# Graph stack on one core: the second layer's split tiles turned by DMA instead of TensorE, s and d gathered in one PSUM bank, feature rows padded

**Profiler page.** The page is one execution under the profiler, slowest core; times in us unless marked ns, Lnnn a source line. Parts: engine busy times, 40 slices in busy tenths (PEclk is TensorE's granted clock), DMA queues, the critical chain, the costliest instruction groups (busy, mean ns, idle before and its releaser), DMA issues.

```text
span 703.4 us, 16536 instructions
## 1 busy us (share of the span) xinstructions
PE 686.2 (98%) x5994; PEld 567.9 (81%) x5994; DVE 528.5 (75%) x988; ACT 393.8 (56%) x525; POOL 148.9 (21%) x239
## 2 busy tenths in 40 slices
PE   5989999999999999999999999999999999999996
PEld 4878854588888888888888888876677778888886
DVE  4878646999898989989899898999432325874564
ACT  7555146887988889798897988643100020123000
POOL 4965422000100000000000000564011102432222
PEclk9999999999999999999999999999999999999999
DMA  8977001000313012030300303013121000210011
GB/s 322 414 294 281 0 3 60 1 1 31 62 31 61 0 34 56 30 60 0 74 16 30 60 0 60 2 30 69 24 46 31 8 1 16 39 30 1 32 47 45
DMA packets 33148, 42.19 MB, mean 60 GB/s; under 512 B 21776, under 2 KB 27856, under 8 KB 30928
## 3 DMA queue, kind: packets, MB, share of 16 engines
q1 hardware_dynamic: 30528, 33.73, 14.7%
q0 software_dynamic: 2016, 7.34, 5.6%
q10 hardware_dynamic: 560, 0.52, 0.2%
HBM read 27.13 MB, written 2.13 MB: 42 GB/s over the span
## 4 chain that ended last, share of the span: by engine, by line
PE 88%; DVE 7%; DMA 1%; POOL 1%; issue 1%; ACT 1%; SPq 0%; DVEq 0%; POOLq 0%; ACTq 0%
PE ps L553 15%; PE ps L554 15%; PE ps L711 14%; PE ps L713 14%; PE ps L712 14%; PE ps L544 9%; PE ps L661 5%; DVE ring_hl L1029 2%; DVE ring_a L1024 2%; PE ps L507 1%; DMA x<-in_x 1%; DVE x L778 1%; POOL ring_a L1159 0%; DVE stat L772 0%; PE ps L536 0%
## 5 line engine op out<-in xcount | busy, mean ns | idle before, releaser
L713 PE MATMUL ps<-arena,ring_hl 128*128 (+1 forms) x1024 | 279.8, 273 | 0.0
L711 PE MATMUL ps<-arena,ring_hl 128*128 (+1 forms) x1024 | 279.0, 272 | 0.4 <-DVE ring_hl L1029 0.4
L712 PE MATMUL ps<-arena,ring_hl 128*128 (+1 forms) x1024 | 278.7, 272 | 0.0
L553 PE MATMUL ps<-arena,adj 128*128 128x256 f16 (+1 forms) x1008 | 227.0, 273 | 0.5 <-issue 0.5
L554 PE MATMUL ps<-arena,adj 128*128 128x256 f16 x1008 | 227.1, 273 | 0.0
L1024 DVE SCALAR_TENSOR_TENSOR ring_a<-rho,gam,ring_a 128x1024 f32<-128x1024 f32 x128 | 163.7, 1279 | 18.0 <-ACT ring_a L438 18.0
L1029 DVE TENSOR_TENSOR ring_hl<-ring_a,ring_hl 128x1024 f16<-128x1024 f32 x128 | 156.5, 1222 | 6.0 <-ACT ring_hl L452 5.9
L452 ACT ACTIVATE ring_hl<-ring_a 128x1024 f16<-128x1024 f32 x128 | 135.2, 1056 | 44.3 <-PE ps L713 31.0
L438 ACT ACTIVATE ring_a<-adj,shift 128x1024 f32<-128x1024 bf16 x128 | 145.6, 1138 | 0.0
L553 PEld LDWEIGHTS ps<-arena,adj 128*128 128x128 bf16 (+1 forms) x1008 | 98.2, 97 | 18.0 <-issue 0.7
L554 PEld LDWEIGHTS ps<-arena,adj 128*128 128x128 bf16 (+1 forms) x1008 | 98.1, 97 | 15.7
(11 more groups left out here) (97 smaller groups left out, 562.0 us busy)
## 6 DMA issues: line engine op xcount, KB each, us to landing
arena<-in_adj SPq DMA_DIRECT2D x16, 1024.0 KB, 9.0
x<-y POOLq DMA_DIRECT2D x14, 512.0 KB, 5.3
rho<-s_scratch SPq DMA_DIRECT2D x8, 512.0 KB, 3.7
out_x<-x SPq DMA_DIRECT2D x16, 128.0 KB, 1.7
x<-in_x SPq DMA_DIRECT2D x3, 512.0 KB, 6.6
arena<-in_L_gnn_W SPq DMA_DIRECT2D x1, 1024.0 KB, 17.0
arena<-in_L_gnn_a SPq DMA_DIRECT2D x1, 1024.0 KB, 19.9
rho<-in_L_gnn_W SPq DMA_DIRECT2D x2, 512.0 KB, 9.8
```

The lines of the kernel that those rows point to most:

```text
L553: nc.tensor.matmul(ps[:, bank, 0:width], lhs, pp[:, j, 0, 0:width], start=(j == 0), stop=False)
L711: nc.tensor.matmul(acc, hi, v_hi, start=(jt == 0), stop=False)
L712: nc.tensor.matmul(ps[:, b, 0:D], hi, v_lo, start=False, stop=False)
L713: ins = nc.tensor.matmul(acc, lo, v_hi, start=False, stop=(jt == T - 1))
```

**Old kernel.**

| | us |
|---|---|
| median of 3 runs | 705.12 (704.3 to 705.67) |
| the profiled execution | 705.41 |
| its span | 703.4 |
| TensorE busy | 686.2 (98%) |
| VectorE busy | 528.5 (75%) |
| ScalarE busy | 393.8 (56%) |
| GpSimd busy | 148.9 (21%) |
| from 48 to 91 us: TensorE, VectorE, ScalarE busy | 43.0, 30.3, 15.5 |
| from 91 to 104 us: TensorE busy | 12.6 of 13.0 |
| an adjacency block, issue to landing | 9.0 |
| its cast: on VectorE, on ScalarE | 1.3, 1.9 |
| granted TensorE clock | 0.999 of full speed |

**Reference program.**

```python
x = layernorm(x + L0(x)); x = layernorm(x + L1(x)); x = layernorm(x + L2(x)); x = layernorm(x + L3(x))

def L0(H, adj, W, b):            # 8 heads of 32
    return adj @ (H @ W) + b
def L1(h, adj, W, a):            # attention, 4 heads of 256
    ht = (h @ W).reshape(N, 4, 256).transpose(1, 0, 2)
    src, dst = einsum(ht, a[:, :256]), einsum(ht, a[:, 256:])
    e = leaky_relu(src[:, :, None] + dst[:, None, :], 0.01) + adj[None]
    return (softmax(e) @ ht).mean(axis=0)
def L2(x, adj, W1, b1, W2, b2):  # two convolutions over concat(x, adj @ x)
    ...
def L3(x, adj, W):               # normalised adjacency
    ...
```

**Patch.** The 16 split tiles of the second layer go into eight slots (in the y buffer, free until attention) and are turned by DMA transposes, issued on the sync queue behind the last adjacency load. TensorE's transposes for them and ScalarE's copies are gone. The 16 projections to s and d now all stand after the first layer's last aggregation, shared out among the first six value halves, and write 8 columns each of one PSUM bank, which VectorE takes out with one operation. The adjacency blocks 7 to 15 are all cast by ScalarE; VectorE casts 6. The low parts of three weights, and of the first three value tiles, take other places in VectorE's order. A feature row in the aggregation's buffers is 264 + 256 elements instead of 258 + 258.

```diff
--- before.py
+++ after.py
@@ -114,8 +114,9 @@
             return v.rearrange(text, **kw) if text else v
 
-        PSET = T * 2 * PW // 2
-        pset = [part(arena, (s * PSET, (s + 1) * PSET), F16, "p (t q f) -> p t q f", t=T, q=2) for s in range(2)]
+        LOW = D + 8
+        PSET = T * (LOW + D) // 2
+        pset = [part(arena, (s * PSET, (s + 1) * PSET), F16, "p (t f) -> p t f", t=T) for s in range(2)]
         own = part(arena, (2 * PSET, 2 * PSET + T * D), F32, "p (t f) -> p t f", t=T)
         hid = part(arena, (2 * PSET + T * D, 2 * PSET + 2 * T * D), F32, "p (t f) -> p t f", t=T)
@@ -139,6 +140,8 @@
         SROWS = H * T
         srow = r_flat[0:SROWS, 0:P]
         prod = part(a_flat, (2 * CH, 2 * CH + H * D), F32, "p (h f) -> p h f", h=H)
+        xg = part(y[:, :, :].rearrange("p a f -> p (a f)"), (0, BANKS * D), F16, "p (s q f) -> p s q f", s=BANKS, q=2)
+        sd_bank = ps[:, 7, 0:2 * H * T].rearrange("p (t c) -> p t c", t=T)
         xt = ring_hl[:, :, :, :].rearrange("p a b c -> p (a b c)").rearrange("p (t c) -> p t c", t=T)
         tbank = [ps[:, 4 + b, 0:KI // 2].bitcast(F16) for b in range(2)]
@@ -205,9 +208,9 @@
         def cast_done(n):
-            if n < FIRST_CASTS:
-                return s_cast, 2 * ((FIRST_LOADS.index(n) if n < STAGES else n) + 1)
-            return (s_cast, n + FIRST_CASTS + 1) if n % 2 == 0 else (s_cast_act, n - FIRST_CASTS + 2)
+            if n < FIRST_CASTS or n == FIRST_CASTS + 1:
+                return s_cast, (FIRST_LOADS.index(n) if n < STAGES else min(n, FIRST_CASTS)) + 1
+            return s_cast_act, max(n - FIRST_CASTS, 1)
         def cast_of(n):
@@ -218,11 +221,11 @@
         def by_pe(k, t):
-            return k * T + t if k < 2 else 2 * T + (k - 3) * (T - EARLY) + t - EARLY
-
-        def conv_turned(t):
-
-            return s_tc[t % 2], 16 * (t // 2 + 1)
+            return t if k == 0 else T + (k - 3) * (T - EARLY) + t - EARLY
+
+        def turned(k, t):
+
+            return s_tc[t % 2], 16 * ((k - 1) * T // 2 + t // 2 + 1)
         def prep_bank(k, u):
@@ -265,6 +268,13 @@
             for n in range(STAGES + 2, NL):
                 load_adj(n)
+            for t in range(T):
+                if t >= 2:
+                    sp.wait_ge(*turned(1, t - 2))
+                sp.wait_ge(s_lo, T + t + 1)
+                sp.dma_start_transpose(xt[:, t, :].rearrange("p (c i) -> p c i", c=2 * K2),
+                                       xg[:, t % BANKS, :, :].rearrange("p q f -> p (q f)")).then_inc(s_tc[t % 2], 16)
+
             sp.wait_ge(s_cap, 1)
             sp.dma_start(s_dram.rearrange("h (t p) -> (h t) p", p=P), srow).then_inc(s_srow, 16)
             sp.wait_ge(s_srow, 16)
@@ -341,7 +351,7 @@
             def take_p(k, t, u):
                 act.wait_ge(s_w, t + (k * T + 1))
                 b = prep_bank(k, u)
-                dst = pset[k % 2][:, at(t, 1), 0, 0:D].rearrange("p a f -> p (a f)")
+                dst = pset[k % 2][:, at(t, 1), 0:D].rearrange("p a f -> p (a f)")
                 src = b[:, D:2 * D] if k in (2, 3) else b[:, 0:D]
                 if k == 4:
                     nc.scalar.activation(tile_of(own, t), src, ACT.Copy, scale=dis2w[:, at(t, 1)])
@@ -364,13 +374,12 @@
                     if t - AHEAD in between:
                         between[t - AHEAD]()
-            def lagged(k, first=0):
+            def lagged(k):
                 def one(t, u):
                     take_t(k, t, u)
-                    if k != 1:
-                        take_p(k, t, u)
-                tiles(act, first, T, one)
+                    take_p(k, t, u)
+                tiles(act, EARLY, T, one)
 
             def w1_hi(kk):
@@ -398,16 +407,8 @@
             nc.scalar.activation(w3[:, 0, :, :], w3f, ACT.Copy, scale=WS).then_inc(s_wh, 1)
             act.wait_ge(s_wa, 4 * K2)
             nc.scalar.activation(was[:, 0], wa[:, :, :, :], ACT.Copy, scale=WS).then_inc(s_wah, 1)
-            casts_after = {0: 7, 1: 9, 2: 11, 4: 13, 5: 15}
-            for t in range(R + 2):
-                take_t(1, t, t % R)
-                if t in casts_after:
-                    cast_n(casts_after[t])
-            lagged(1, R + 2)
-            act.wait_ge(s_turn, 1)
-            act.wait_ge(s_wl, 3)
-            nc.scalar.activation(srow, ps[0:SROWS, 7, 0:P], ACT.Copy).then_inc(s_sr, 1)
-
+            for n in range(FIRST_CASTS + 2, NL):
+                cast_n(n)
             def rho_exp(h, q):
                 act.wait_ge(ld_rho[q], (h + 1) * 16)
@@ -422,8 +423,14 @@
                         val[0][:, at(t, 1), 2 * half:2 * half + 2, 0:D].rearrange("p a h f -> p (a h) f"),
                         ps[:, 2 * u + half, :].rearrange("p (h f) -> p h f", h=2), ACT.Copy, scale=1 / WS)\
                       .then_inc(s_yh, 1)
-            tiles(act, 0, T - 2 * R, value_hi)
-
+            for t in range(R - 1):
+                value_hi(t, t)
+            act.wait_ge(s_turn, 1)
+            act.wait_ge(s_wl, 4)
+            nc.scalar.activation(srow, ps[0:SROWS, 7, 0:P], ACT.Copy).then_inc(s_sr, 1)
+            tiles(act, R - 1, T - 2 * R, value_hi)
+
+            act.wait_ge(s_wl, 5)
             act.wait_ge(s_bias, 2)
             for h in range(H):
                 nc.scalar.activation(gam[:, h, :], dall[:, :, h], ACT.Exp, scale=1 - SLOPE, bias=bias_g[:, h:h + 1])\
@@ -513,8 +520,8 @@
             def project(k, t, u):
                 if k == 0 and isinstance(t, int) and t == 0:
                     pe.wait_ge(s_wl, 1)
-                if k == 2:
-                    pe.wait_ge(*conv_turned(t))
+                if k in (1, 2):
+                    pe.wait_ge(*turned(k, t))
                 elif k > 2 and not (isinstance(t, int) and t >= EARLY):
                     pe.wait_ge(s_td, by_dma(k, t))
                 else:
@@ -523,7 +530,7 @@
                     pe.wait_ge(s_ev, BANKS * (GROUPS - 1) + 1 + t)
                 elif k == 2:
                     pe.wait_ge(s_c, t + (k * T + 1 - R))
-                elif not (isinstance(t, int) and k == 0 and t < 2):
+                elif k != 1 and not (isinstance(t, int) and k == 0 and t < 2):
                     pe.wait_ge(s_c, t + (k * T - 1))
                 xtt = tile_of(xt, t)
                 bank = prep_bank(k, u)
@@ -533,7 +540,7 @@
                 steps = [(a, b, kk) for kk in range(K2) for a, b in TERMS]
                 if k == 1:
                     for n, (a, b, kk) in enumerate(steps):
-                        ins = nc.tensor.matmul(bank[:, 0:2 * H], xpart(a, kk),
+                        ins = nc.tensor.matmul(sd_bank[:, t, :], xpart(a, kk),
                                                was[:, b, kk, :, :].rearrange("p s h -> p (s h)"),
                                                start=(n == 0), stop=(n == len(steps) - 1))
                     ins.then_inc(s_w, 1)
@@ -550,8 +557,8 @@
                 width = D + 1 if a == 0 else D
                 pp = pset[k % 2]
                 lhs = adj[:, j, at(it * P, P)]
-                nc.tensor.matmul(ps[:, bank, 0:width], lhs, pp[:, j, 0, 0:width], start=(j == 0), stop=False)
-                ins = nc.tensor.matmul(ps[:, bank, 0:D], lhs, pp[:, j, 1, 0:D], start=False, stop=(j == T - 1))
+                nc.tensor.matmul(ps[:, bank, 0:width], lhs, pp[:, j, 0:width], start=(j == 0), stop=False)
+                ins = nc.tensor.matmul(ps[:, bank, 0:D], lhs, pp[:, j, LOW:LOW + D], start=False, stop=(j == T - 1))
                 if done:
                     ins.then_inc(s_acc, 1)
@@ -608,9 +615,7 @@
                     for j in range(T):
                         if j % JH == 0:
                             ready(t, u, j // JH)
-                        if j == T // 4 and prep and knext < 3:
-                            transpose(knext, t - R - 1, (u - 1) % R)
-                        if j == (T - 2 if knext in (3, 4) else T // 2 + 2) and prep:
+                        if j == T - 2 and prep:
                             project(knext, t - R - 1, (u - 1) % R)
                         agg_step(a, k, t, u, j, j == T - 1)
                 one(R, 0)
@@ -643,13 +648,11 @@
             def cast_ready(t, u, half):
-                if half == 0:
-                    pe.wait_ge(s_cast, t + (FIRST_CASTS + 1 - u % 2))
+                if isinstance(t, int):
+                    pe.wait_ge(*cast_done(t - u % 2 + half))
                 else:
-                    pe.wait_ge(s_cast_act, t + (3 - FIRST_CASTS - u % 2))
-                if isinstance(t, int) and t == R + 1:
-                    pe.wait_ge(s_was, 1)
-            rest(0, 1, cast_ready)
+                    pe.wait_ge(s_cast_act, t + (half - u % 2 - FIRST_CASTS))
+            rest(0, None, cast_ready)
 
             def values_half(t, u, half):
@@ -667,24 +670,21 @@
                 for half in range(2):
                     values_half(t, u, half)
-            pe.wait_ge(s_wl, 5)
-            transpose(1, T - R - 1, R - 1)
-            transpose(1, T - R, 0)
-            for n in range(R):
```

(112 more changed lines are left out.)

**Outcome.** Run time went down by 1.4%.

The kernel takes 695.29 us (694.93 to 696.29, four runs), against 704.71 us for the kernel before in the same comparison: a ratio of 0.986, with a 95% interval from 0.9845 to 0.9874.

What follows compares the result with a forecast made beforehand. TensorE was taken to bound the stretch where the change acts; 3.6 + 2.3 + 0.6 - 0.4 = 6.1 us off 705.12 us gave 699.0 us, with a range of 697.0 to 701.8.

Steps and rivals of the forecast that it cites:

- the padding: Feature rows in the aggregation: padding should do nothing, for TensorE's rate follows the columns; no term in the sum.
- the projections: Projections to s and d only move: 0.20 us for six narrow matmuls, sixteen times before and after.
- the casts moved to ScalarE: Casts all on ScalarE, nine times 1.9 us, fit into the 35 us before the last is needed.
- Sixteen times four transposes: Second layer's tiles leave TensorE's stream: two tiles' eight transposes take 0.45 us, so sixteen tiles give back about 3.6 us.
- The pause for GpSimd's low part of tile 0: Before the first transpose in the aggregation: TensorE's wait of 2.3 us for GpSimd should go.
- VectorE's at the values: At a value projection: TensorE's wait of 0.6 us should go, as VectorE takes the first values ahead of the scalar chain.
- The new hand-over of s: Turn of s followed directly by the last value half: one exposed hand-over added, about 0.4 us.
- room for the last tile: After the aggregation: low part and DMA transpose take 7.4 us, covered by over 10 us of value halves and projections.
- The strongest way to the other side: Sixteen DMA transposes, begun near 62 us, might take 4.8 us each to land; the kernel would then take about 706 us.

Runs made afterwards that it cites:

- the first four experiments: Padding alone in the kernel before: 703.31 us; changed kernel without padding: 697.60; with low part off the boundary: 696.21; with sixteen TensorE transpose sets put back: 698.50.
- the last experiment: Changed kernel with sixteen sets of TensorE transposes put back and, before the first, the wait for GpSimd's low part of tile 0: 700.91 us.

**Why the gain was larger than predicted.**

**The main cause.** In the first 130 us TensorE is the bound (busy in 109.6 of the 110 us from 20 to 130 in the changed kernel), and the change shortens its stream: by the transposes, by the waits that came with them, and by 2.3 us that the padding gives and that were forecast at nothing. Those 2.3 us are most of the 3.3 us by which the gain of 9.4 us exceeds the forecast 6.1. The two profiled executions account for the gain. Each piece of TensorE's work is counted from its start to the start of the next one:

| TensorE, from its first to its last aggregation matmul, us | before | after | gain |
|---|---|---|---|
| sixteen sets of transposes | 3.6 | 0 | 3.6 |
| the pause before the first of them | 2.4 | 0 | 2.4 |
| value matmuls, with a wait for VectorE before | 42.3 | 41.6 | 0.7 |
| the turn of s, with the wait for its copy after | 0.4 | 0.8 | -0.4 |
| sixteen projections to s and d | 3.0 | 2.4 | 0.6 |
| first layer's aggregation matmuls | 57.3 | 56.3 | 1.0 |
| attention | 337.9 | 337.7 | 0.2 |
| from the last attention matmul to the last aggregation matmul | 220.9 | 219.6 | 1.3 |

These are 9.4 us, as the medians say; the first layer's own preparation, not listed, is the same in both. The first four rows are what the prediction counted: they give 6.3 us, where it had 6.1. Two of the terms have an experiment. The transposes put back alone in the changed kernel cost 3.2 us by the medians, and 3.6 us between the same two matmuls of the traces. The padding taken out alone costs 2.3 us, the sum of the two aggregation rows. The other 3.3 us rest on the traces alone: the two waits, the turn of s, the projections. Nor were the casts moved to ScalarE and the gathering of s and d in one bank run by themselves; in the changed kernel's trace TensorE waits for neither. Attention did not change, and its 0.2 us is the spread between traces.

**A smaller miss: the projections.** The prediction said that the projections to s and d only move, at 0.20 us each before and after. In the kernel before ten of the sixteen took 0.15 us, and six among other work 0.18 to 0.50; behind one another after the aggregation nearly all take 0.15, which is the 0.6 us. More than half of it is a single one, which the chain of waits of the kernel before gives 0.54 us (start us, us, what) where the next has 0.13. Why it took so long is not shown.

```profile
...
65.01 0.54 PE ps L536 x6
...
69.45 0.13 PE ps L536 x6
...
```

**The step that failed: the padding.** The prediction said that padding the feature rows should do nothing, since TensorE's rate follows the columns, and gave it no term. The rate follows the columns only to within 1 to 4%: start to start, an aggregation matmul took 110.3 ns in the later layers and 111.4 ns in the first with rows of 1032 bytes, and 109.2 and 109.6 ns with rows of 1040. Over some 2,000 such matmuls that is 2.3 us, with the padding taken out of the changed kernel (697.60 us), or 1.5 us with the padding alone added to the old one (703.31 us). It is also why the later layers, which the prediction did not look at, got 1.3 us shorter: with the padding taken out, they took 221.0 us again, against 220.9 before and 219.6 in the changed kernel.

Which rows cost more can be read from the timelines, if the matmuls are sorted by the source tile j. With rows of 1032 bytes, those of even j start at a multiple of 16 bytes and those of odd j 8 bytes past one; the low part starts 516 bytes further on, 4 or 12 past. The table has the aggregations that go tile by tile, and for the kernel before also one that takes four tiles together, where the two parts of a row are read four times running:

| mean distance to the next start, ns | high, even j | high, odd j | low, even j | low, odd j |
|---|---|---|---|---|
| rows of 1032 bytes (starts 0, 8, 4, 12 past), later layers | 108.7 | 113.2 | 108.0 | 111.7 |
| the same, four tiles together | 109.3 | 108.7 | 109.0 | 112.3 |
| the same rows, first layer | 110.2 | 112.8 | 112.1 | 111.4 |
| rows of 1040 bytes, low part at 516 (0, 0, 4, 4), later layers | 109.3 | 109.1 | 109.2 | 109.2 |
| the same, first layer | 109.4 | 109.1 | 112.0 | 111.7 |
| rows of 1040 bytes, low part at 528 (all 0), later layers | 109.2 | 109.0 | 109.3 | 109.3 |
| the same, first layer | 110.1 | 110.0 | 109.3 | 109.0 |

Where every start is at a multiple of 16 bytes, no mean is over 110.1 ns. Off it, 2 to 4 ns more come in some places and not in others: a start 8 past costs tile by tile and not with four tiles together, one 4 past costs in the first layer, whose high parts have 257 columns, and not in the later ones, and one 12 past costs everywhere. So "any row off the boundary costs" does not hold, and neither does a rule by the start alone. What decides it stays open; that the padded layout avoids it is shown.

The Trainium skill's page "SBUF — State Buffer" (Specifications) says that SBUF has 16-byte cachelines and that each cross to a new line pays a penalty. The traces agree in that rows at multiples of 16 bytes never paid, and not as to every crossing: a row of 512 bytes touches one more group of 16 bytes whether it starts 4, 8 or 12 past, and these cost from nothing to 4 ns here. The page "TensorE: Matmul & The Clock Gate" of the Trainium skill (Wait — 56ns, not 53.3ns?) has the distance at the full clock as the columns over 2.4 GHz plus about 2.5 ns, an estimate of 109.2 ns for 256 columns. The trace agrees with it where the rows are padded (109.2 ns in the later layers), and not with the old layout (110.3 ns).

**What was right.** Sixteen times four transposes were counted at 3.6 us by their length. They take 3.6 us in the trace, and put back alone they cost 3.2 us by the medians (1.9 to 4.2 by the extremes of the runs). The pause for GpSimd's low part of tile 0 and VectorE's at the values went away as forecast. That a pause at that place reaches the end was shown by a kernel with the transposes and the wait both put back: a pause of 1.1 us made the first layer's aggregation 1.2 us longer than with the transposes alone, and nothing up to the last attention matmul took that back. The new hand-over of s was put at 0.4 us and is 0.4 us in the waits.

**What was right by little.** The prediction left room for the last tile: 7.4 us for its way through VectorE, GpSimd and the DMA, against over 10 us of value halves and projections. The way took about 10 us, since GpSimd's low part of that tile ran for 3.5 us instead of 0.67: VectorE now writes the low parts of three weights at that moment. The turned tile came at 91.7 us, its projection started at 91.7, and TensorE lost about 0.06 us to it. The step held within that, with nothing to spare. The same pair of engines made the pause in the kernel before, where the low part of tile 0 took 2.7 us, beside a cast and the low part of a weight on VectorE:

```profile
...
44.47 1.22 DVE L741 CAST adj<-arena 128x2048 bf16<-128x2048 f32 x1
44.75 2.68 POOL L1159 TENSOR_TENSOR ring_a<-x,ring_a 128x256 f16<-128x256 f16 x1 [0.96 <-DVE ring_a L848]
45.61 1.29 DVE L953 SCALAR_TENSOR_TENSOR w2a<-rho,w2a 128x512 f16<-128x512 f32 x2
...
64.65 1.22 DVE L741 CAST adj<-arena 128x2048 bf16<-128x2048 f32 x1
64.76 1.63 POOL L1159 TENSOR_TENSOR ring_a<-x,ring_a 128x256 f16<-128x256 f16 x1 [1.28 <-DVE ring_a L848]
...
```

Beside a cast alone it took 1.6 us. The Trainium skill's page "SBUF — State Buffer" (Who interferes with whom) says that GpSimd shares a port pair with VectorE, that a VectorE instruction with two SBUF inputs contends there with a GpSimd instruction that reads SBUF, and that one in a 2-port mode, which casts can enter, blocks it if it came first. The trace agrees as to the times: 3.5, 2.7 and 1.6 us beside such work, 0.67 us otherwise.

**The strongest way to the other side** was that the DMA transposes, which begin only behind the last load, would be slow. It did not come about. They began at 54 us and not near 62, and took a median of 2.4 us to landing, as other transposes had shown before; one took 9.4 us, and TensorE waited for none but the last.

```profile
...
L275 SPq DMA_TRANSPOSE ring_hl<-y x16: 1189/1217/2612, 54.3 to 89.3; - x16
...
DMA to landing us min/median/max: 2.4/2.4/9.4
...
```

**What to carry to other kernels.**

Where matmuls of one shape run in the thousands, look at the distance between their starts, and sort it by the address of the moving row: 1 to 2 ns on each of 2,000 matmuls was a quarter of this change's gain, for four elements more a row and a low part moved by six. Don't price a layout change at nothing because the instructions stay the same. And what stands in the bound engine's stream costs its length plus the wait that it brings along: here the transposes were 3.2 us by the run that put them back, and the pause before the first of them 2.4 us more by the trace.

**What the runs showed of the hardware.**

- Matmuls of 256 f16 columns whose moving row starts at a multiple of 16 bytes, all rows around them too, took 109.0 to 109.3 ns from start to start at full granted clock. With rows 4, 8 or 12 bytes past such a multiple among them the means were 108.0 to 113.2 ns, dearest at 8 and 12 past in aggregations that go tile by tile. At 4 past it was 112.0 ns with a 257-column row ahead and 109.2 without.
- A pause of TensorE of 2.3 us can cost more than itself. In the kernel before with the padding alone it was followed by 3.5 us at a granted clock of 0.51; in the profiled execution of the kernel before the same pause was followed by a clock of 1.00. It fits that seventeen executions of the kernel before, beside the first four experiments, took 704.0 to 705.1 us where the mean granted clock was 0.998 or 0.999, and 705.2 to 707.5 us where it was 0.997; of seven more beside the last experiment one took 705.5 us at 1.000, so the clock is not all of it. Nor is a mean that is 0.001 or 0.002 lower always a loss: in the profiled execution of the changed kernel (mean 0.998) the clock stands at 0.50 in the last 3 us, from 690 us on, when TensorE is done, and the slowest of that kernel's four executions, 696.29 us, is the one with a mean of 1.000. It was not tested by itself.
- Loads of x in the first microseconds moved the start of the aggregation by up to 2 us between profiled executions (18.9 to 21.0 us), so stretches are better compared from a common event than from the span's start.
